# A graph convolution with residual and layer norm on one core: products with W in fp32, x and A loaded in another order

### What does this kernel compute?

```python
def reference(x, adj, W1, W2, W3):        # x: 1354 x 128, adj: 1354 x 1354 of zeros and ones, W: 128 x 128, all fp32
    A2 = adj @ adj
    A3 = A2 @ adj
    f = (adj @ x @ W1 + A2 @ x @ W2 + A3 @ x @ W3) / 3.0
    return layernorm(x + f)               # over the 128 features, eps 1e-5
```

### What was edited?

The products of x with W1, W2 and W3 are taken in fp32 from one copy of x turned and from W as loaded, and no longer from high and low fp32r parts: one product per tile with W3 in place of four, one with W1 or W2 in place of two, and the instructions that split x and W go. The loads of x are shared by the queues of SyncE and ScalarE, ahead of A; the rest of x goes out from SyncE and W3 from ScalarE. ScalarE loads the right halves of tiles 0 to 4 of A; SyncE loads the rest. There are 12 warm-up products in place of 8. The last store goes out from ScalarE, and the last steps of the layer norm on VectorE stand in another order. A path for a general A, which this input does not take, is changed to match and is left out here.

```diff
-WARM = 8
+WARM = 12
 SLOTS = 4
+SHARED = 5
...
-        x_t = sb("x_t", [P, T, 2, P], F32R)
+        x_t = sb("x_t", [P, T, P], F32)
         w_sb = sb("w_sb", [P, 3, F], F32)
-        w_pair = sb("w_pair", [P, 3, 2, F], F32R)
...
+        last_out = sp_out.pop()[1:]
+        outs = len(sp_out) + 1
...
-            for dst, src in x_dmas:
+            for dst, src in x_dmas[:G // 2]:
                 sp.dma_start(dst, src).then_inc(x_in, 16)
-            sp.dma_start(w_sb[:, 2, :], w3).then_inc(w3_in, 16)
+            sp.wait_ge(x_pad_ready, 1)
+            sp.dma_start(x_sb[(G - 1) * Q:(G - 1) * Q + REST, TF, :], x[N - REST:N, :]).then_inc(x_rest_in, 16)
             for t in range(T):
-                for dst, src in a_dmas(t)[:G // 2]:
+                tile = a_dmas(t)
+                for g in (0, 1) if t < SHARED else (0, 2, 1, 3):
+                    dst, src = tile[g]
                     sp.dma_start(dst, src).then_inc(a_in[t], 16)
...
-            nc.gpsimd.memset(x_sb[(G - 1) * Q:, TF:, :], 0.0).then_inc(pads_ready, 1)
-            pool.wait_ge(pads_ready, 1)
-            pool.dma_start(x_sb[(G - 1) * Q:(G - 1) * Q + REST, TF, :], x[N - REST:N, :]).then_inc(x_rest_in, 16)
...
-            pool.wait_ge(pads_ready, 2)
-            for i, w in enumerate((w1, w2)):
+            for i, w in ((1, w2), (0, w1)):
                 pool.dma_start(w_sb[:, i, :], w).then_inc(w12_in, 16)
+            pool.wait_ge(pads_ready, 1)
             for dst, src in a_rest:
                 pool.dma_start(dst, src).then_inc(a_rest_in, 16)
-            pool.wait_ge(w_high, 2)
-            pool.wait_ge(w12_in, 32)
-            nc.gpsimd.tensor_tensor(w_pair[:, 0:2, 1, :], w_sb[:, 0:2, :], w_pair[:, 0:2, 0, :].bitcast(F32),
-                                    ALU.subtract).then_inc(w12_ready, 1)
...
-            load_right(0, 4)
+            for dst, src in x_dmas[G // 2:]:
+                act.dma_start(dst, src).then_inc(x_in, 16)
+            act.dma_start(w_sb[:, 2, :], w3).then_inc(w3_in, 16)
             act.wait_ge(consts_ready, 1)
             nc.scalar.activation(std[:, 0:1], eps[:, :], ACT.Sqrt)
-            act.wait_ge(w3_in, 16)
-            nc.scalar.activation(w_pair[:, 2, 0, :], w_sb[:, 2, :], ACT.Copy).then_inc(w_high, 1)
+            load_right(0, 2)
             for i, (a, b) in enumerate(XG):
                 act.wait_ge(xt_done, i + 1)
-                nc.scalar.activation(x_t[:, a:b, 0, :], in_bank(xt_ps[i], b - a), ACT.Copy).then_inc(xt_high, 1)
-            load_right(4, 8)
+                nc.scalar.activation(x_t[:, a:b, :], in_bank(xt_ps[i], b - a), ACT.Copy).then_inc(xt_ready, 1)
+            load_right(2, 3)
             for i, (a, b) in enumerate(XG):
                 act.wait_ge(v0_done, i + 1)
                 nc.scalar.activation(v[0][:, a:b, 0, :], in_bank(v0_ps[i], b - a), ACT.Copy).then_inc(v0_high, 1)
-                if i == 0:
-                    act.wait_ge(w12_in, 32)
-                    nc.scalar.activation(w_pair[:, 0:2, 0, :], w_sb[:, 0:2, :], ACT.Copy).then_inc(w_high, 1)
-                    store_at(0)
-                    load_right(8, T)
+            store_at(0)
+            load_right(3, SHARED)
...
+            act.wait_ge(y_ready, T)
+            act.dma_start(*last_out).then_inc(sp_out_done, 16)
...
+            nc.vector.memset(x_sb[(G - 1) * Q:, TF:, :], 0.0).then_inc(x_pad_ready, 1)
...
-            dve.wait_ge(w_high, 1)
-            nc.vector.tensor_tensor(w_pair[:, 2, 1, :], w_sb[:, 2, :], w_pair[:, 2, 0, :].bitcast(F32),
-                                    ALU.subtract).then_inc(w_ready, 1)
-            for i, (a, b) in enumerate(XG):
-                dve.wait_ge(xt_high, i + 1)
-                nc.vector.tensor_tensor(x_t[:, a:b, 1, :], in_bank(xt_ps[i], b - a), x_t[:, a:b, 0, :].bitcast(F32),
-                                        ALU.subtract).then_inc(xt_ready, 1)
             turn_a(0)
             for i, (a, b) in enumerate(XG):
                 dve.wait_ge(v0_high, i + 1)
                 nc.vector.tensor_tensor(v[0][:, a:b, 1, :], in_bank(v0_ps[i], b - a), v[0][:, a:b, 0, :].bitcast(F32),
                                         ALU.subtract).then_inc(v0_ready, 1)
-                if i == 0:
-                    turn_a(1)
-            for t in range(2, LEAD + 1):
+            for t in range(1, LEAD + 1):
...
+            take_stats(T - 2)
+            take_moments(T - 2)
             third_of_low(T - 1)
-            take_stats(T - 2)
+            invert(T - 3)
             third_of_high(T - 1)
-            take_moments(T - 2)
-            invert(T - 3)
+            invert(T - 2)
             take_stats(T - 1)
             normalise(T - 3)
             take_moments(T - 1)
-            invert(T - 2)
             normalise(T - 2)
...
-            def times_w(ps, t, w, stop):
-
-                nc.tensor.matmul(ps, x_t[:, t, 0, :], w_pair[:, w, :, :].rearrange("p h f -> p (h f)"), start=True, stop=False)
-                return nc.tensor.matmul(ps, x_t[:, t, 1, :], w_pair[:, w, :, :].rearrange("p h f -> p (h f)"),
-                                        start=False, stop=stop)
-
-
-            pe.wait_ge(w_ready, 1)
+            pe.wait_ge(w3_in, 16)
             for i, (a, b) in enumerate(XG):
                 pe.wait_ge(xt_ready, i + 1)
                 if i:
                     pe.wait_ge(xt_ready, 2)
                 for t in range(a, b):
-                    for h in range(4):
-                        mm = nc.tensor.matmul(v0_ps[i][:, (t - a) * F:(t - a + 1) * F], x_t[:, t, h // 2, :],
-                                              w_pair[:, 2, h % 2, :], start=(h == 0), stop=(h == 3))
+                    mm = nc.tensor.matmul(v0_ps[i][:, (t - a) * F:(t - a + 1) * F], x_t[:, t, :], w_sb[:, 2, :],
+                                          start=True, stop=True)
                 mm.then_inc(v0_done, 1)
-            pe.wait_ge(w12_ready, 1)
+            pe.wait_ge(w12_in, 32)
...
-                        times_w(ps, t, 1 - p, False)
+                        nc.tensor.matmul(ps[:, 0:F], x_t[:, t, :], w_sb[:, 1 - p, :], start=True, stop=False,
+                                         skip_group_check=True)
...
-                                          start=(p == 2 and s == 0), stop=(s == T - 1))
+                                          start=(p == 2 and s == 0), stop=(s == T - 1), skip_group_check=p < 2)
```

More of the change, by code:

```diff
@@ L79, in gnn_resnorm @@
         g_factor = [sb(f"g_factor{i}", [P, T, F], F32) for i in range(2)]
-        g_xt = sb("g_xt", [P, 2, P], F32R)
+        g_xt = sb("g_xt", [P, P], F32)
         a_stage = a_turned[:, 0, :, :]
@@ L139, in gnn_resnorm @@
         assert verdict < 3 * T - 1
[L142 to L145, removed]
+        warm_ready, ident_ready, x_pad_ready, pads_ready, columns_ready, consts_ready = map(
+            sem, ("warm_ready", "ident_ready", "x_pad_ready", "pads_ready", "columns_ready", "consts_ready"))
+        x_in, x_rest_in, w3_in, w12_in = map(sem, ("x_in", "x_rest_in", "w3_in", "w12_in"))
         a_rest_in = sem("a_rest_in")
         a_in = [sem(f"a_in{t}") for t in range(T)]
-        xt_done, xt_high, xt_ready = map(sem, ("xt_done", "xt_high", "xt_ready"))
+        xt_done, xt_ready = map(sem, ("xt_done", "xt_ready"))
         v0_done, v0_high, v0_ready = map(sem, ("v0_done", "v0_high", "v0_ready"))
@@ L156, in gnn_resnorm @@
             sem, ("stats_ready", "mom_ready", "std_ready", "rstd_ready", "y_ready", "sp_out_done", "pool_out_done"))
-        g_rows, g_at, g_x, g_mm, g_part, g_sum = map(sem, ("g_rows", "g_at", "g_x", "g_mm", "g_part", "g_sum"))
+        g_rows, g_at, g_x, g_mm, g_sum = map(sem, ("g_rows", "g_at", "g_x", "g_mm", "g_sum"))
         x_dmas = []
@@ L224, in _ @@
                 sp.wait_ge(y_ready, 2 * T)
-                for _, dst, src in sp_out + pool_out:
+                sp.wait_ge(sp_out_done, 16 * outs)
+                for _, dst, src in sp_out + pool_out + [(2 * T, *last_out)]:
                     sp.dma_start(dst, src).then_inc(sp_out_done, 16)
-                sp.wait_ge(sp_out_done, 16 * (2 * len(sp_out) + len(pool_out)))
-            sp.wait_ge(sp_out_done, 16 * len(sp_out))
+                sp.wait_ge(sp_out_done, 16 * (2 * outs + len(pool_out)))
+            sp.wait_ge(sp_out_done, 16 * outs)
             sp.wait_ge(pool_out_done, 16 * len(pool_out))
@@ L345, in turn_a @@
                     dve.wait_ge(a_rest_in, 16 * len(a_rest))
-                dve.wait_ge(pads_ready, 2)
+                dve.wait_ge(pads_ready, 1)
                 dve.wait_ge(columns_ready, 2)
@@ L461, in _ @@
             with dve.If(general > 0):
-                dve.wait_ge(sp_out_done, 16 * len(sp_out))
+                dve.wait_ge(sp_out_done, 16 * outs)
                 dve.wait_ge(pool_out_done, 16 * len(pool_out))
@@ L469, in _ @@
                         if q < 3:
-                            nc.vector.tensor_copy(g_xt[:, :, :], x_t[:, bass.ds(t, 1), :, :].rearrange(
```

(8 more changed lines are left out.)

### Where does the old version spend its time?

The page is one execution under the profiler, slowest core; times in us unless marked ns, Lnnn a source line. Parts: engine busy times, 40 slices in busy tenths (PEclk is TensorE's granted clock), DMA queues, the critical chain, the costliest instruction groups (busy, mean ns, idle before and its releaser), DMA issues.

```text
span 78.7 us, 1359 instructions
## 1 busy us (share of the span) xinstructions
PE 66.7 (85%) x472; PEld 63.4 (81%) x472; DVE 51.6 (66%) x123; ACT 38.7 (49%) x78; POOL 18.1 (23%) x41
## 2 busy tenths in 40 slices
PE   3940299999999999999999999999999999998000
PEld 1300289999999999999999999999999999997000
DVE  3800049455373999999996666995269888877900
ACT  0051063082286288887777553999339622112200
POOL 5695000030000202222211322344640003003020
PEclk9999655555555999999999999999999999999995
DMA  0999999999999991000000000000000001203321
GB/s 16 243 254 206 246 315 284 216 209 313 369 368 370 374 357 51 0 0 0 0 8 4 0 4 0 0 0 0 8 0 0 0 0 33 67 0 80 95 54 36
DMA packets 9189, 9.01 MB, mean 115 GB/s; under 512 B 1090, under 2 KB 9118, under 8 KB 9182
## 3 DMA queue, kind: packets, MB, share of 16 engines
q1 hardware_dynamic: 5822, 5.11, 24.9%
q10 hardware_dynamic: 3040, 3.50, 15.8%
q0 software_dynamic: 320, 0.31, 1.3%
HBM read 8.22 MB, written 0.69 MB: 113 GB/s over the span
## 4 chain that ended last, share of the span: by engine, by line
PE 77%; DMA 9%; issue 4%; SPq 2%; DVE 1%; POOL 1%; POOLq 1%
PE bank L552 53%; PE bank L527 12%; DMA x_sb<-in_x_dram 9%; PE bank L515 4%; PE bank L516 4%; PE bank L510 3%; SPq L213 2%; POOL out_dram L259 1%; POOLq L44 1%; DVE t_sb L407 0%; DVE y_sb L399 0%; DVE stats L419 0%; DVE moments L423 0%; PE bank L560 0%; DVE y_sb L414 0%
## 5 line engine op out<-in xcount | busy, mean ns | idle before, releaser
L552 PE MATMUL bank<-v_even,a_t 128*128 128x256 f32 x242 | 32.1, 289 | 0.0
L552 PEld LDWEIGHTS bank<-v_even,a_t 128*128 128x128 f32 x242 | 31.0, 198 | 0.0
L350 DVE STREAM_TRANSPOSE a_turned<-a_nat 128x1408 f32<-128x1408 f32 x11 | 18.0, 1633 | 0.0
L266 ACT ACTIVATE a_t<-a_turned 128x1408 fp32r<-128x1408 f32 x11 | 15.2, 1379 | 4.7 <-DVE a_turned L350 4.7
L552 PE MATMUL bank<-v_odd,a_t 128*128 128x256 f32 x121 | 17.1, 283 | 0.0
L552 PEld LDWEIGHTS bank<-v_odd,a_t 128*128 128x128 f32 x121 | 15.7, 192 | 0.0
L375 DVE TENSOR_REDUCE u_sb<-bank 128x128 f32<-128x256 f32 x22 | 8.9, 416 | 7.7 <-PE bank L552 7.5
L255 POOL TENSOR_TENSOR v_odd<-u_sb,v_odd 128x128 fp32r<-128x128 f32 x11 | 5.1, 462 | 23.9 <-ACT v_odd L308 23.9
L527 PEld LDWEIGHTS bank<-w_pair,x_t 128*128 128x128 f32 x44 | 9.5, 332 | 0.4 <-issue 0.4
L527 PE MATMUL bank<-w_pair,x_t 128*128 128x128 f32 x44 | 9.6, 416 | 0.0
L273 ACT ACTIVATE low_out<-a_nat 128x704 bf16<-128x704 uint16 x12 | 9.3, 779 | 0.1
(11 more groups left out here) (40 smaller groups left out, 51.6 us busy)
## 6 DMA issues: line engine op xcount, KB each, us to landing
a_nat<-in_adj_dram SPq DMA_DIRECT2D x18, 176.0 KB, 11.6
a_nat<-in_adj_dram ACTq DMA_DIRECT2D x9, 176.0 KB, 9.2
a_nat<-in_adj_dram ACTq DMA_DIRECT2D x9, 149.0 KB, 9.1
x_sb<-in_x_dram SPq DMA_DIRECT2D x3, 176.0 KB, 4.9
a_nat<-in_adj_dram SPq DMA_DIRECT2D x4, 132.0 KB, 12.0
out_dram<-y_sb SPq DMA_DIRECT2D x5, 64.0 KB
a_nat<-in_adj_dram ACTq DMA_DIRECT2D x2, 132.0 KB, 11.9
out_dram<-y_sb SPq DMA_DIRECT2D x5, 48.0 KB
```

Of the source, the lines that this page charges most:

```text
L266: nc.scalar.activation(a_t[:, t, :, :], a_turned[:, t % NT, :, :], ACT.Copy).then_inc(at_ready, 1)
L350: nc.vector.transpose(a_turned[:, t % NT, :, :].rearrange("p s (h r) -> p h s r", r=Q), a_nat[:, t, :, :].rearrange("p h (s c) -> p h s c" ...
L552: mm = nc.tensor.matmul(ps, a_t[:, t, s, :], v[p][:, s, :, :].rearrange("p h f -> p (h f)"), start=(p == 2 and s == 0), stop=(s == T - 1))
```

### How fast was the old version?

| | us |
|---|---|
| time, median of 3 runs | 80.48 (80.12 to 80.76) |
| profiled execution, its own time | 80.49 |
| span of its profile | 78.7 |
| TensorE matmul busy (85% of the span) | 66.7 |
| VectorE busy (66%) | 51.6 |
| ScalarE busy (49%) | 38.7 |
| turning one tile of A on VectorE, 11 of them, each | 1.63 |
| storing one tile of A on ScalarE, each | 1.38 |
| 99 products of 128x256 in one piece of the chain from 56.42 us on | 11.88 (0.12 each) |
| mean transfer over the span | 115 GB/s |

### What did the forecast say?

TensorE's chain of waits up to the first pass over A was taken as the bound: first pass at 15.8 us, 7.7 us earlier, plus the 57.0 us behind it, less 0.3 us, given as 72.4 us, range 70.0 to 75.4.

### What happened to the run time?

The edit saved 6.8% of the run time.

The kernel now takes 74.28 us (median of 10 runs, 73.70 to 74.64), before 80.19 us (10 runs, 78.99 to 80.76): ratio 0.9324, 95% interval 0.9275 to 0.9374. The profiled execution took 74.22 us, its span is 72.4 us. Ratios go by the faster runs of each kernel, and for the kernel before they matter: beside the experiments five of its 19 runs took 77.3 to 78.4 us at a mean granted clock of 0.99, and the others 79.8 to 81.5 us, most of them at 0.87 to 0.88 as in the profile shown, so that against its fastest executions the change gains 3 to 4 us and not 5.9.

The account below looks back on a forecast made before the run.

Parts of the forecast that it names:

- x ahead of A on both queues: Loads of x, no longer sharing queues with A: the last piece lands at about 5.7 us, if half its 6.97 us remains.
- Warm-up until 6.6 us as the next limit: TensorE's start: twelve warm-up matmuls at 0.45 us end at 6.6 us and set the start, 2.8 us earlier.
- Turning x and x W3 done by 13.9 us: TensorE before the first pass: x turned by 9.2 us, products with W3 done by 13.9 us, about 0.43 us each.
- the clock, for which the text allowed 2 us: Clock low from 9.8 to 25.6 us in the kernel before: if it rose sooner, 2 us more would go.
- The loads that SyncE issues are "early enough for tile 10": SyncE's queue: about 37 issues at 0.74 us each end near 29 us, early enough for tile 10 at about 35 us.
- everything behind the start hardly changes: From the start of the first pass over A to the end: the 57.0 us there hardly change.
- The allowance for late right halves of tiles 2 to 4: Loads of A in the first pass: late right halves of these tiles could cost 2 us.
- The store from ScalarE and fewer products with W, 0.3 us: Behind the start of the first pass: the store moved to ScalarE and fewer W products give 0.3 us.
- The slower side, half clock through the whole first pass, 85 us: First pass: TensorE, waiting for tiles, keeps half clock; 160 products add 13 us net, 85 us; chance of slower 0.03.

### Why the prediction held, and which of its terms did not

The prediction was 72.4 us, from 70.0 to 75.4: the first pass over A, which had begun at 23.44 us, 7.7 us earlier, and everything behind it as long as before (its terms add up to 72.5). The measured 74.28 us lies inside the range, and the direction and the place were right, but two terms were off in opposite directions: the start came 3.9 us sooner than forecast, and the first pass took 5.4 us longer. That the number came out within 1.9 us is partly luck.

- **x ahead of A on both queues: right.** It was to be there by 5.7 us; TensorE began to turn it at 5.87 us.
- **Warm-up until 6.6 us as the next limit: wrong.** The last four of the twelve products followed each other at 0.2 us, twice as fast as the first eight at 0.43 us, and the warm-up was over at 5.46 us.
- **Turning x and x W3 done by 13.9 us: too late by about 4 us.** They were priced at half clock, 2.6 and 4.7 us, as the trace of before had it. They took 1.39 and 2.69 us. An fp32 product was estimated at 0.43 us; it took 0.245 us at full clock, and no run has all 11 at half clock. The mis-sized term is the clock, for which the text allowed 2 us. So the first pass began at 11.81 us, 11.6 us earlier and not 7.7.
- **The loads that SyncE issues are "early enough for tile 10", and everything behind the start hardly changes: the step that failed.** It counted when SyncE issues its last load, not when the loads land, and it looked at the last tile alone. SyncE was done issuing at 23.8 us, sooner than the 29 us foretold, and the last tile was not waited for; but a load issued at 17.2 us landed at 30.4 us, and four earlier tiles kept TensorE waiting. The first pass grew from 21.8 to 27.2 us. Of these 5.4 us, 2.2 are waits for tiles that landed late. Another 1.5 are a wait for tile 1, which had landed but which VectorE, in the changed order, turned only behind splitting x W3 into its two parts. The other 1.7 are more busy time of TensorE. The clock, at half for 3.4 us behind the first gaps, makes about 0.5 us of these, by an estimate: products of the kernel after lost 1.4 us to it (eleven took 2.72 in place of 1.58 us, eight 1.31 in place of 1.06), but the first 22 of the pass before were at half clock too and lost 0.9 us (3.58 in place of 2.64). The rest was not taken apart. The allowance for late right halves of tiles 2 to 4 was 2 us.
- **The store from ScalarE and fewer products with W, 0.3 us: not seen.** From TensorE's last product to the end it is 6.1 us in both profiles. A product with W1 or W2 is now one in fp32 in place of two, but it shows as two instructions and takes 0.22 in place of 0.24 us; passes two and three took 27.3 in place of 27.4 us.
- **The slower side, half clock through the whole first pass, 85 us: did not come.** The clock fell once, for about 3.4 us, and a run of the same kernel at a mean granted clock of 0.99 took 74.07 us, hardly less than the profiled one at 0.95 with 74.22 us.

The main cause of the 5.9 us (6.3 us between the spans of the two profiles) is the earlier start of the first pass, 11.6 us, less the 5.4 us that the first pass itself grew. Of the 11.6 us, 3.5 are the earlier x (turned from 5.87 in place of 9.41 us on); 5.7 are the clock, 1.2 in turning x and 4.5 in the products with W3; and 2.4 are the fp32 form of these products. The last two go by a run with the change's loads and the fp32r parts, whose 44 products with W3 took 5.10 us at full clock, against 9.62 us at half clock before and 2.69 us for the 11 in fp32. TensorE now stands for 0.4 us between the warm-up and x, before for 4.6 us; whether the earlier x or the four more warm-up products kept the clock up was not tried apart.

Neither part of the change gains much by itself. With the fp32 products alone the kernel took 78.8 us: they were done 6.8 us sooner, but ScalarE was issuing loads of A for 7.0 us around them and did not pass the factor on. With the loads, warm-up and stores alone it took 79.6 us: the first pass began 8.7 us sooner, but a right half issued at 13 us came at 23 us and TensorE stood for 5.2 us. Both lie within the spread of the kernel before (77.3 to 80.7 us in the runs beside them).

Most of the 5.4 us that went back is the rate of the loads. A load fills 32 partitions, a quarter of a tile; the left half of a tile lies in partitions 0 to 63, the right half in 64 to 127. From 20 to 32 us nothing but SyncE's loads moves, in turn to either half, at 250 GB/s; before, SyncE wrote the lower half and ScalarE the upper half, and the two moved 370 GB/s from 20 us on. With the right halves all from ScalarE again, early and spread out, the rate was 380 GB/s, the first pass took 21.7 us and the kernel 70.3 us. With the same two queues, each loading quarters of both halves in turn, the rate was about 250 GB/s and the time 76.0 us. So what counts is that each queue keeps to its half; why a queue that changes between the halves is slower was not taken apart. What was not tried by itself is the earlier issue of the right halves of tiles 2 to 4; the second of these runs has it too, and it was not enough.

The Trainium skill, page "SBUF — State Buffer", section "Door 1: The DMA port swizzle", says that partitions 0 to 63 reach only 8 of the 16 ports by which a DMA enters SBUF, and 64 to 127 the other 8, with about 218 GB/s for 8. The trace of the kernel before agrees: from 14 to 18 us, when only SyncE's left halves move, it shows 212 GB/s. The same page, section "Can I just issue two DMAs to hit both halves?", holds that two concurrent transfers to different halves gain 6% only over a single one. Here one queue on one half moved 212 GB/s and two queues, each kept busy on its own half, 370 to 380, so the measurement decides: they do add up.

What the fp32 form is worth in the whole kernel depends on the clock and on ScalarE's order. At full clock it is the 2.4 us above. With all right halves from ScalarE, fp32 against parts made 6.4 us (70.3 against 76.7 us), with the clock falling in the parts' products and TensorE waiting 2.4 us for the parts of x.

### What carries over to other kernels?

When a change moves a stage forward, forecast for every tile, not only the last, when it lands and not when its load is issued: work out from the trace how many bytes must have come by then, and at what rate. Loads that fill 32 or 64 partitions at a time want two queues, one kept to each half of the partitions: here 380 against 250 GB/s. An engine that issues loads in the order of its program may hold up its own work (eight loads kept ScalarE for 4.0 us with finished products to be copied behind them), so when the work around them gets faster, its loads may come to stand in the way.

### What did the runs show of the hardware?

- Rate by partitions, in loads of 32 partitions: one queue on the lower half alone 212 GB/s (kernel before, 14 to 18 us); one queue alternating between halves 250 to 264 (kernel after, 20 to 32 us); two queues, each alternating, about 250; two queues, each kept to one half, 370 to 383.
- The clock. In the kernel before it was at half through all 9.62 us of the 44 fp32r products with W3, though TensorE had no gap in them; it had stood for 4.6 us ahead of turning x. With the fp32r parts and all right halves from ScalarE the clock fell from full to half about 2 us into the same 44 products (7.83 us); TensorE had stood for 2.4 us just ahead. With the fp32r parts and the change's loads it had stood for 0.7 us, and they ran at full clock (5.10 us). The 11 fp32 products in their place took 2.69 us in four profiles, and 2.97 us in the fifth, where TensorE had stood for 4.7 us and turned x at half clock (2.58 us) just before. The Trainium skill, page "TensorE: Matmul & The Clock Gate", section "What's actually happening", says that the default is the throttled state and that activity releases it. The warm-up agrees by its times, 0.43 us each for the first eight products and 0.2 us for the last four, though the profile's clock row shows both at full; the 9.62 us without a gap do not agree. Whether the form of the products or the pause ahead of them makes the difference was not tested.
- A load on a queue that had little to do can start late. ScalarE's, issued at 13.0 us in the kernel with the change's loads and the fp32r parts, began to move at 18.0 us and were there at 23.3 us; in the kernel before, loads issued from 12.0 us on began to move at 17.5 us. ScalarE's queue moved nothing for 4.3 and 4.1 us ahead of them, while SyncE's queue moved loads issued earlier. In the kernel of 70.3 us, with all right halves from ScalarE, early and spread out, its queue never stood still. That the late loads stood behind SyncE's is likely, but no run isolates it.
